# Clearing constants once, moving a norm's root between casts, and reordering products around the router

## What was changed

The blocks, the ones and the shift tiles of the context attentions move into a tensor that lives through the kernel, and GpSimd clears them in the load stage; the clears at the head of each context attention go. (The causal attention of L3 reuses that memory for its mixed rows.) In the context attentions ScalarE runs a one-column square root first and takes the norm's root after the first cast of the keys; the casts, the transposes and the copies of features change places. The idle products during the norm become 10 + 3 * (tiles left) / 2 and then 16, where they were 24 and 24 in the expert stages and 18 and 18 in three others. In the gated experts the gate and up products of unit 0 come before the router's, the first half's features are waited for alone, and the router's exponentials come after unit 0's Silu.

```diff
 class Held:
+    def clear(self, pool):
+        pool.memset(self.blocks[:, :, :, :], 0.0)
+        pool.memset(self.ones[:, :, 8:], 0.0)
+        pool.memset(self.ones[:, :, 0:8], 1.0)
+        pool.memset(self.shift[:, :, :, :], 0.0)
+        pool.memset(self.shiftT[:, :, :], 0.0)
...
 def load_stage
+                held.clear(pool)
...
 Entry.on_tensor
-        for part in range(2 if idle else 0):
+        for part, idle in enumerate((10 + 3 * (NT - self.norm.early) // 2, 16)):
...
 stacked_attention, GpSimd
-                pool.memset(blocks[:, :, :, :], 0.0).then_inc(sig["consts"].sem, 1)
-                pool.memset(ones[:, :], 0.0).then_inc(sig["consts"].sem, 1)
-                pool.memset(shift[:, :, :, :], 0.0).then_inc(sig["consts"].sem, 1)
-                pool.memset(shiftT[:, :, :], 0.0).then_inc(sig["consts"].sem, 1)
...
 stacked_attention, TensorE
                 values(1)
-                take_off(K, 1, 0)
                 entry.begin_turns()
                 for t in range(4):
                     entry.turn(pe, t)
-                take_off(K, 1, 1)
+                take_off(K, 1, 0)
                 for t in range(4, NT):
                     entry.turn(pe, t)
+                take_off(K, 1, 1)
                 project(Q, 0)
...
 stacked_attention, ScalarE
+                act.activation(rec[:, 0:1], core.eps_cols[:, 0:1], ACT.Sqrt)
                 act.wait_ge(*held.loaded(held_count))
-
-                for part in range(3):
-                    cast(K, 0, part)
+                cast(K, 0, 0)
                 entry.root(act)
+                cast(K, 0, 1)
+                cast(K, 0, 2)
                 cast(K, 1, 0)
+                entry.take(act, 0)
                 cast(K, 1, 1)
-                entry.take(act, 0)
+                entry.take(act, 1)
                 cast(K, 1, 2)
-                entry.take(act, 1)
...
 gated_experts, TensorE
                     for h in range(2):
+                        if n == 0:
+                            entry.features(pe, h)
...
-                entry.on_tensor(pe, 24)
+                entry.on_tensor(pe)
+                gate_and_up(0)
                 pe.wait_ge(*loaded(16))
-                entry.features(pe)
                 routing.logits_on_tensor(pe)
-                gate_and_up(0)
...
 gated_experts, ScalarE
-                routing.on_scalar(act)
                 for n in range(units):
+                    if n == 1:
+                        routing.on_scalar(act)
...
 gated_experts, VectorE
+                hidden(0)
                 routing.on_vector(dve)
-                hidden(0)
```

More of the change, by code:

```diff
@@ L169, in normalise, with load_stage @@
                                  ALU.subtract, ALU.mult)
-def load_stage(core, x, context, ident, ident16, next_loads):
+def load_stage(core, x, context, ident, ident16, held, next_loads):
     nc = core.nc
@@ L222, in on_gpsimd, with on_tensor @@
         pass
-    def on_tensor(self, pe, idle=0):
+    def on_tensor(self, pe):
         pass
@@ L344, in _, with causal_attention @@
             sp.wait_ge(*entry.copied(32))
-def causal_attention(core, w, dim, wk_s, wk_loaded, wk_count):
+def causal_attention(core, w, held, dim, wk_s, wk_loaded, wk_count):
     nc, ps = core.nc, core.ps
@@ L405, in causal_attention @@
         mx = sb("mx", [P, 2, TPB, HG])
-        shift = sb("shift", [P, 2, TPB, P], BF16)
-        shiftT = sb("shiftT", [P, 2, S], BF16)
+        shift, shiftT = held.shift, held.shiftT
         probs = sb("probs", [P, SLOTS, HG, SEEN])
@@ L411, in causal_attention @@
         parts = sb("parts", [P, S], BF16)
-        mixedT = sb("mixedT", [P, 2, NG, S])
+        mixedT = held.blocks[:, :, :, :].rearrange("p t h r -> p (t h r)")[:, 0:2 * NG * S]\
+            .rearrange("p (b n s) -> p b n s", b=2, n=NG)
         mask_i, mask_f = sb("mask_i", [P, P], I32), sb("mask_f", [P, P])
@@ L771, in sb @@
             return ctx.enter_context(core.nc.sbuf_tensor("held_" + name, shape, dt))
+        NG, HG, WIDE, DIM = 4, 4, 32, 8
+        self.blocks = sb("blocks", [P, NT, HG, NG * (WIDE + DIM)])
+        self.ones = sb("ones", [P, NG, WIDE + DIM])
+        self.shift = sb("shift", [P, 2, TPB, P], BF16)
+        self.shiftT = sb("shiftT", [P, 2, S], BF16)
         self.mats = sb("mats", [P, 4, P])
@@ L809, in stacked_attention @@
     WIDE = 32
-    ROW = NG * (WIDE + DIM)
     SHIFTS = HR + 2 * HG
@@ L833, in stacked_attention @@
         rows = sb("rows", [P, 2, PAIRS, TOK], BF16)
-        blocks = sb("blocks", [P, NT, HG, ROW])
-        ones = sb("ones", [P, ROW])
         mx = sb("mx", [P, 2, HG, TPB])
-        shift = sb("shift", [P, 2, TPB, P], BF16)
-        shiftT = sb("shiftT", [P, 2, S], BF16)
         probs = sb("probs", [P, 2, 2, 2, TPB, S])
@@ L853, in stacked_attention @@
         sel, held_count = held.sel, held.count
+        blocks, shift, shiftT = held.blocks, held.shift, held.shiftT
+        ones = held.ones[:, :, :].rearrange("p g e -> p (g e)")
         q_rows, k_rows = rows[:, Q, :, :], rows[:, K, :, :]
@@ L900, in _ @@
             def _(pool):
-                pool.memset(blocks[:, :, :, :], 0.0).then_inc(sig["consts"].sem, 1)
-                pool.memset(ones[:, :], 0.0).then_inc(sig["consts"].sem, 1)
-                pool.memset(shift[:, :, :, :], 0.0).then_inc(sig["consts"].sem, 1)
-                pool.memset(shiftT[:, :, :], 0.0).then_inc(sig["consts"].sem, 1)
-                pool.wait_ge(*sig["consts"](2))
-                pool.memset(ones[:, :].rearrange("p (g e) -> p g e", g=NG)[:, :, 0:DIM], 1.0)\
-                    .then_inc(sig["consts"].sem, 1)
                 if biased:
@@ L972, in _ @@
                 if masked:
-                    pe.wait_ge(*sig["consts"](7))
+                    pe.wait_ge(*sig["consts"](2))
                     for t in range(TPB):
@@ L978, in _ @@
                                          core.ident16[:, :]).then_inc(sig["mask_turned"].sem, 1)
-                pe.wait_ge(*sig["consts"](8 if masked else 5))
+                if masked:
+                    pe.wait_ge(*sig["consts"](3))
                 if biased:
@@ L1152, in take_mixed @@
                        .then_inc(sig["mixed_taken"].sem, 1)
-                act.wait_ge(*sig["consts"](4))
                 take_shift(0)
@@ L1176, in _ @@
                 dve.wait_ge(*held.loaded(held_count))
-                dve.wait_ge(*sig["consts"](1))
                 for half in range(2):
@@ L1196, in _ @@
                 if masked:
-                    dve.wait_ge(*sig["consts"](6))
+                    dve.wait_ge(*sig["consts"](1))
                     dve.tensor_scalar(mask_q[:, :, :], mask_f[:, :, :], 0.0, -1e30, ALU.is_equal, ALU.mult)\
@@ L1243, in add_output @@
                        .then_inc(sig["y_added"].sem, 1)
-                dve.wait_ge(*sig["consts"](4))
                 for u in range(UNITS + 3):
@@ L1734, in _ @@
             def _(pe):
-                entry.on_tensor(pe, 18)
+                entry.on_tensor(pe)
                 entry.features(pe)
@@ L2879, in build @@
             lambda: reshaped_attention(core, of("L3a")),
-            lambda: causal_attention(core, of("L3x"), 64, wk_s, wk_loaded, 16),
+            lambda: causal_attention(core, of("L3x"), held, 64, wk_s, wk_loaded, 16),
             lambda: gated_experts(core, of("L3f"), units=18, per_expert=2, scores=8, rule="softmax"),
@@ L2893, in build @@
         signals, to_clear, stage, loads = begin(first)
-        load_stage(core, d["x"], d["context"], d["ident"], d["ident16"], loads + held.loads(of("L0x"), first=True))
+        load_stage(core, d["x"], d["context"], d["ident"], d["ident16"], held, loads + held.loads(of("L0x"), first=True))
         entry, done = Loaded(), None
```

## The program it belongs to

```python
x = _layernorm(x + _L0_attn_ref(x, ...))
x = _layernorm(x + _L0_xattn_ref(x, ctx_1024, ctx_1024, ...))    # 16 heads of 8; also L1 (masked) and L2
x = _layernorm(x + _L0_ffn_ref(x, ...))                          # 16 experts, top 2, and a shared one
...
# L2 feed-forward, in short
probs = jax.nn.softmax(jnp.einsum('bsh,eh->bse', x, router_w), axis=-1)
weights, indices = jax.lax.top_k(probs, K)
h13 = jnp.einsum('bsh,ehi->bsei', x, w13)
gate, up = jnp.split(h13, 2, axis=-1)
h = jax.nn.silu(gate) * up
y = jnp.einsum('bsei,eih->bseh', h, w2)
```

## Where the time went without the edit

| what | value |
|---|---|
| time, median of 3 runs | 1416.08 us (1413.49 to 1417.09) |
| the profiled execution's own time | 1411.81 us |
| its span | 1409.1 us |
| TensorE busy | 1197.0 us (85%) |
| VectorE busy | 889.6 us (63%) |
| ScalarE busy | 523.6 us (37%) |
| GpSimd busy | 224.9 us (16%) |
| mean granted TensorE clock | 0.92 |

### One profiled run, no edit

The page is one execution under the profiler, slowest core; times in us unless marked ns, Lnnn a source line. Parts: engine busy times, 40 slices in busy tenths (PEclk is TensorE's granted clock), DMA queues, the critical chain, the costliest instruction groups (busy, mean ns, idle before and its releaser), DMA issues. The chain is left out here.

```text
span 1409.1 us, 21082 instructions
## 1 busy us (share of the span) xinstructions
PE 1197.0 (85%) x8044; PEld 677.2 (48%) x8063; DVE 889.6 (63%) x1664; ACT 523.6 (37%) x845; POOL 224.9 (16%) x146
## 2 busy tenths in 40 slices
PE   5699998956776767999999827999988789997997
PEld 4345565322222325334677513456665345666564
DVE  3675667689999996554422496854458644554455
ACT  1464222553333332343433314642237444332221
POOL 0100000119888871000000001000000200000000
PEclk9899999878788888999999957999999999998999
DMA  2701011204444434300111007001110100000110
GB/s 59 159 22 34 28 35 52 84 19 133 164 150 149 155 129 110 78 1 1 54 30 46 9 0 168 13 25 34 35 40 2 57 0 2 2 2 24 28 40 27
DMA packets 61910, 77.48 MB, mean 55 GB/s; under 512 B 6689, under 2 KB 50345, under 8 KB 61810
## 3 DMA queue, kind: packets, MB, share of 16 engines
q1 hardware_dynamic: 61810, 76.14, 18.9%
HBM read 65.90 MB, written 10.22 MB: 54 GB/s over the span
## 5 line engine op out<-in xcount | busy, mean ns | idle before, releaser
L2564 PE MATMUL ps<-mb_hc,ident 128*128 128x512 f32 x192 | 113.1, 724 | 59.5 <-DVE mb_hc L2733 59.5
L2464 POOL TENSOR_TENSOR mb_dbu<-mb_du,mb_b_row 128x1024 f32<-128x1024 f32 x64 | 149.2, 2352 | 83.0 <-DVE mb_du L2699 57.9
L1211 DVE TENSOR_REDUCE sa_mx<-ps 128x4 f32<-128x1024 f32 x96 | 116.6, 1223 | 68.7 <-PE ps L1008 67.9
L1464 DVE TENSOR_TENSOR ff_hid<-ff_gate,ps 128x512 f32<-128x512 f32 x104 | 71.5, 688 | 116.1 <-PE ps L1413 99.7
L1138 ACT ACTIVATE sa_probs<-ps 128x1024 f32<-128x1024 f32 x96 | 98.3, 1024 | 101.8 <-PE ps L1043 101.8
L1451 ACT ACTIVATE ff_gate<-ps 128x512 f32<-128x512 f32 x104 | 62.0, 597 | 194.1 <-PE ps L1409 194.1
L2654 ACT ACTIVATE ps<-mb_delta,mb_a 128x1020 f32<-128x1020 f32 x64 | 71.1, 1111 | 142.1 <-DVE ps L2726 142.1
L2726 DVE TENSOR_TENSOR_SCAN ps<-ps,mb_dbu 128x1024 f32<-128x1024 f32 x48 | 110.3, 2298 | 6.2
L1425 PEld LDWEIGHTS ps<-ff_ring,ff_hid 128*128 128x128 f32 x832 | 100.6, 192 | 23.5 <-issue 23.5
L1409 PE MATMUL ps<-x_feat,ff_ring 128*128 128x512 f32 x208 | 108.8, 605 | 0.0
L1413 PE MATMUL ps<-x_feat,ff_ring 128*128 128x512 f32 x208 | 107.9, 601 | 0.0
(11 more groups left out here) (353 smaller groups left out, 1992.8 us busy)
## 6 DMA issues: line engine op xcount, KB each, us to landing
mb_b_row<-L1a_bc SPq DMA_DIRECT2D x32, 512.0 KB, 4.9
mb_c_row<-L1a_bc SPq DMA_DIRECT2D x32, 512.0 KB, 4.0
ne_ring<-in_L1f_mats SPq DMA_DIRECT2D x8, 512.0 KB, 3.6
ff_ring<-in_L0f_units SPq DMA_DIRECT2D x18, 192.0 KB, 2.4
ff_ring<-in_L3f_units SPq DMA_DIRECT2D x18, 192.0 KB, 2.4
ff_ring<-in_L2f_units SPq DMA_DIRECT2D x16, 192.0 KB, 2.4
sa_rows<-L0x_copies SPq DMA_DIRECT2D x12, 192.0 KB, 3.9
sa_rows<-L1x_copies SPq DMA_DIRECT2D x12, 192.0 KB, 4.2
```

The costliest lines, as they stand in the source:

```text
L1211: dve.tensor_reduce(mx[:, u % 2, 2 * p:2 * p + 2, :].rearrange("p a t -> p (a t)"), ps[:, 2 * p:2 * p + 2, :].rearrange("p a (t k) -> p (a ...
L1464: dve.tensor_tensor(hid[:, n % 2, h, :], gate[:, n % 2, h, :], ps[:, UP + h, :], ALU.mult)\
L2464: pool.tensor_tensor(dbu[:, k % INPUTS, :], du[:, n // N, h, :], b_row[:, n % 2, :], ALU.mult)\
L2564: last = pe.matmul(ps[:, 4 + 2 * h + n, :], core.ident[:, :], hc[:, i % 2, n * HALF:(n + 1) * HALF], start=False, stop=k // 2 % N == N - 1)
```

## Timing with the edit

Run time went down by 0.82%.

The changed kernel takes 1404.82 us (median of 7 runs, 1398.61 to 1407.11) where the kernel before, run beside it, takes 1415.89 (7 runs, 1413.49 to 1417.92): 11.1 us less, a ratio of 0.9918 with a 95% interval of 0.9902 to 0.9934. Where the rest of the 11.1 us arises no trace shows.

A forecast was written before the change was run, and what follows sets the result against it. The prediction took chains of short steps at the heads of stages to set the pace, with the long loops behind only shifting. Savings of 4 + 3 + 1 + 1 = 9 us gave 1407 us, range 1400 to 1414.

The forecast's parts named there:

- The earlier start of unit 0: Gated experts: gate products need only half of the features and start about 1.1 us sooner, three times: 3 us.
- The clock: Head of L0's experts, where the clock was low: rising earlier gives back 1 to 3 us, counted as 1.
- Fewer idle products: L2's experts: 48 idle products ran past the first scaled tiles; 29 end in time, giving about 1 us.
- the forecast's own way to the other side: Four expert heads: fewer idle products leave the clock low, about 4.7 us more each for router and products; 1423 us; slower 0.07.
- The context attentions: Three context attentions: without the clear and with the table loaded ahead, 1.3 us saved in each, 4 us.
- the norm's chain: Head of a context attention: the root can run at about 41.0, so some 2 us leave this chain.
- The moved clear: Load stage: the clear of the blocks, moved there, fits beside the first loads.

## Review

### Why the prediction of 1407 us came out close, and where its terms were wrong

The forecast was 1407 us, from a sum of 4 us for three context attentions, 3 for unit 0's products starting sooner in three expert stages, 1 for fewer idle products and 1 for the clock. The kernel took 1404.8. The direction and the time hold; three of the four terms were mis-sized or placed wrongly, and one cost was not foreseen. That the total came so close is partly luck: the clock gave about 4 us more at the experts' heads than was counted, and other stages gave about 5 us back that were not counted.

The main cause of the gain is the new order in the gated experts. That order alone, with the old idle products, took 1408.8 us against 1414.8, 6.0 of the 11.1 us, and the three expert stages took 4.3, 1.4 and 2.7 us less than before, as in the whole change. The second cause is the pair in L1's context attention: 3.3 us, the clear gone and the root moved.

- **The earlier start of unit 0, 3 us: right.** Waiting for half of the features starts TensorE's long run 0.9, 1.3 and 0.9 us sooner after the start of the stage in L0, L2 and L3. With the order kept and the wait put back on both halves, the experts of L2 and L3 were 1.0 us longer each.
- **The clock, 1 us: far too small.** In L0 the router and unit 0's four products took 3.04 and 5.59 us before and 1.71 and 3.44 after, 3.5 us in all, at a granted clock of 0.57 and 0.62 before and 1.00 after; in L3 the order without the early start gave 1.7 of the 2.7 us, at a clock of 1.00 instead of 0.98. In the whole change the mean granted clock of these stages is 1.00, against 0.97 and 0.98. I had counted on the clock rising somewhat earlier; it never fell. In L0 this hung on the start too: with the new order but the old start, unit 0's first products ran at half speed again (1.91 us for the second, against 1.02) and the stage took 105.4 us instead of 102.7. What a low spell costs also depends on what it falls on: with only the context attentions' order changed, it fell on the idle products ahead of L0's experts, and that stage, unedited, took 104.4 us instead of 107.0, while the context attention before it took 2.6 us more.
- **Fewer idle products, 1 us in L2: wrong in sign when alone, nothing beside the rest.** In the changed kernel they do end before the scaled tiles in L2, as argued (at 937.60, the scaling starting at 937.88). But with the new counts alone L2's experts took 96.3 us against 93.4, since the router and unit 0 behind them ran partly at half clock, and the kernel was 0.19% slower (0.09 to 0.29). It is the forecast's own way to the other side (fewer idle products leave the clock low), in one of the four stages that it named and at 2.9 us instead of the 4.7 it counted. With the new order it does not show: 91.95 us with 29 idle products, 91.96 with 48.
- **The context attentions, 1.3 us in each of three: the sum right by luck, its shares wrong.** They gave 0.05, 3.3 and 1.1 us (the last hardly beyond the scatter of single executions: L2's took 95.8 to 97.4 us in four kernels that leave it alone, and 94.7 here). Some 2 us did leave the norm's chain: in L0 the scaling of the tiles starts 3.4 us after the stage's start instead of 5.6. But I took that chain as what sets the end of each head. It does in L1, where the mask is made behind it: that came 16.97 us after the stage's start before, 17.00 with the clear alone moved, 17.09 with the root alone moved, 17.20 and 16.98 with the experts' order or the idle counts alone, and 13.92 with the whole change. Two waits that ended within half a us of each other (VectorE held by GpSimd's clear, ScalarE's casts and table load ahead of the root) hid each other. In L0 and L2 it is the DMA of the rows that ends last: the wait for it grew from 1.45 to 3.10 us in L0 and took the whole gain. With the DMAs of later batches' key and query parts queued behind the first rows, these two heads came 2.2 and 1.8 us sooner and the kernel took 1398.8 us.
- **Not foreseen: time given back.** The two attentions of L3 took 2.0 us more each, at a clock of 0.93 against 0.95 and 0.94 against 0.96. The L3 attention's first key products, eight in a row, took 3.47 us instead of 1.99. Their instructions are not the reason: in the kernel that only queues the keys' DMA otherwise they took 72.6 and 188.1 us again. What differs is the clock, in two stretches of some 20 us: 0.75 for 0.92 around the border of the two attentions and 0.67 for 0.83 inside the causal one. What decides where a low spell falls stays open, and so does why L1's experts took 1.2 us longer in every kernel with the new order in the gated experts.

The clear and the context attentions' order were not timed as a pair by themselves; that they give some 3 us together is read from L1's stage, where no other part of the change acts on the head. The mask's 3.05 us is the firmer figure there, as the stage's length also varied unedited (125.8 us with the idle counts alone, against 126.9). The moved clear costs nothing where it went: the first context attention begins at 38.89 us, against 38.80.

### What to carry to other kernels

When a chain waits for two things that end together, take both away or expect nothing; a trace shows only the later of them. Before counting an earlier step in full, look at what ends last behind it in each stage: here the same edit gave 3.3 us where a mask followed, and 0.05 and 1.1 where rows came through DRAM. Useful long products started early and ahead of short ones did more for the clock in this kernel than the count of idle products did, and a gain or loss of a few us in a stage that was not edited may be the clock, so read the granted clock beside the stage's length.

### What the runs showed of the hardware that was not expected

- A long clear by GpSimd held one of VectorE's tiny operations, but not all of VectorE's work. During the 4.36 us clear the statistics of eight tiles ran in 1.65 us, just as without it (1.64), while the variance, a 128x8 operation on two scalars, took 2.13 to 3.54 us instead of 0.17. It ended within 0.03 us of the end of a clear each time, at 3.54 us with the third of several in a row. A 128x8 reciprocal that started behind a held variance ended with it, after 2.32 us instead of 0.20; whether the clear held it too is not shown. The Trainium skill's page "SBUF — State Buffer", section "SBUF: two separate sides", says that the port pair which the two engines share is locked for a whole instruction and the other engine blocks fully, where VectorE's operation runs in a 2-port performance mode (or reads two inputs from SBUF while GpSimd's reads SBUF too). The traces agree with that for the variance, which ended at a clear's end; in which mode it ran they do not show.
- The square root's table load takes 1.28 us, and the root starts 1.30 us after the load's start (41.97 and 43.27 in L0 before the change), right behind a cast. The Trainium skill's page "ScalarE: Activation LUTs", section "What ACT_TABLE_LOAD costs", gives the same 1283 ns, but adds a drain of about 1380 ns to each switch; here no such time stands on either side of the load, so the measured 1.30 us is the price of a switch.
